# Graph kernel on one core: edge tiles gathered once into a ring of 32, and the mixing's matmuls of a batch ahead of its sums

### What is the reference?

```python
def _L1_gnn_ref(h, W1, a1, W2, a2, src, dst):
    z = einsum('ni,hoi->nho', h, W1)                  # 4 heads of 64
    e = leaky(es[src] + ed[dst]); alpha = segment_softmax(e, dst, n)
    m = segment_sum(alpha[:, :, None] * z[src], dst, n)
    z2 = elu(m.reshape(n, 256)) @ W2.T
    e2 = leaky((z2 @ a2[:256])[src] + (z2 @ a2[256:])[dst])
    return segment_sum(segment_softmax(e2, dst, n)[:, None] * z2[src], dst, n)

def _L1_mix_ref(x, w_qkv, w_out, b_out):
    q, k, v = split(x @ w_qkv, 3)                     # 8 heads of 64
    k, v = inst_norm(k), inst_norm(v)
    dots = einsum('bhnd,bhne->bhde', k, v)
    return (einsum('bhnd,bhde->bhne', q, dots) / n) @ w_out + b_out

x = x + _L1_gnn_ref(xn, ..., src, dst) + _L1_mix_ref(xn[None], ...)[0]
```

### What was edited?

In the preparation the edges' sources are also laid out by tile, each tile once (`tile_src`), beside the layout by pair. The first odds stage loads that layout and stores the residual x to DRAM. In both sums stages GpSimd gathers each tile once, 98 batches of four gathers in place of 110, into a ring of 32 tiles; VectorE finds the tile of a pair as the pair's number less its window, modulo 32, in registers, and makes the product of a batch in two instructions. Its register loads take in the windows of one batch more. GpSimd still runs at most four batches ahead of VectorE's products. The mixing's buffers of the first sums stage lie where x was, and x is loaded back once their last matmul is done. On PE the mixing's matmuls of a batch now stand ahead of the batch's sums. Semaphores that are only declared are left out of the diff.

```diff
@@ -41,6 +41,8 @@
 DEEP = 4
 NB = -(-(ET + NT - 1) // (BP * 2 * DEEP)) * 2 * DEEP
 NBR = -(-(ET + NT - 1) // BP)
+RING = 32
+NGR = ET // BP
 NP = NB * BP
 BLK = 2
 PB = NP // BLK
@@ -154,10 +156,16 @@
         df = sb("df", [PB, BLK, EW])
         dr = sb("dr", [PB, BLK, EW])
         low = sb("low", [PB, BLK, EW], I32)
+        linear = sb("linear", [NGR, BATCH * P], I32)
+        linear_f = sb("linear_f", [NGR, BATCH * P])
+        tile_src = sb("tile_src", [P, -(-NGR // DEEP) * DEEP * BATCH], I32)
         wide = sb("wide", [NT, NP], I32)
         wide_f = sb("wide_f", [NT, NP])
         pstart = ps("pstart", [P, EROWS])
         pT = ps("pT", [P, 2, 512])
+        pL = ps("pL", [P, BATCH, NGR])
@@ -183,6 +191,7 @@
                 sp.dma_start(first[:, :], k.dst_pad[:, 0:1].rearrange("a b -> b a"),
                              allow_slow_non_contiguous=True).then_inc(firsts_in, 16)
+                sp.dma_start(linear[:, :], k.src_pad[0:ET, :].rearrange("(r t) e -> r (t e)", t=BP)).then_inc(linear_in, 16)
                 sp.wait_ge(dve, 8)
                 sp.dma_start(k.win_dram.rearrange("b p -> p b"), win_i[:, :],
@@ -193,8 +202,11 @@
                 sp.dma_start(wide[:, :], k.win_dram.rearrange("b p -> (b p)").partition_broadcast(NT)).then_inc(wide_in, 16)
                 sp.wait_ge(rows_kept, 5)
                 sp.dma_start(k.rows_dram.rearrange("(q p) w e -> p q w e", q=BLK), k.rows[:, :, :, :]).then_inc(rows_out, 16)
+                sp.wait_ge(tile_src_ready, 2)
+                sp.dma_start(k.tile_src_dram, tile_src[:, :]).then_inc(tile_src_out, 16)
                 sp.wait_ge(rows_out, 16)
                 sp.wait_ge(x_in, 32)
+                sp.wait_ge(tile_src_out, 16)
             @block.gpsimd
             def _(pool):
@@ -266,6 +278,9 @@
                 dv.tensor_copy(k.rows[:, :, 1, :], dr[:, :, :]).then_inc(rows_kept, 1)
                 dv.wait_ge(low_ready, 1)
                 dv.tensor_copy(k.rows[:, :, 0, :], low[:, :, :]).then_inc(rows_kept, 1)
+                dv.memset(tile_src[:, NGR * BATCH:], 0).then_inc(tile_src_ready, 1)
+                dv.wait_ge(linear_in, 16)
+                dv.tensor_copy(linear_f[:, :], linear[:, :]).then_inc(linear_ready, 1)
                 dv.wait_ge(wide_in, 16)
                 dv.tensor_copy(wide_f[:, :], wide[:, :]).then_inc(wide_ready, 1)
                 dv.wait_ge(wide_ready, 1)
@@ -275,6 +290,8 @@
                     for n, to in enumerate((k.rel, k.src)):
                         pairs = to[:, b * PB * SUB:(b + 1) * PB * SUB].rearrange("p (i s) -> p s i", s=SUB)
                         dv.tensor_copy(pairs, pT[:, n, b * EW:(b + 1) * EW].rearrange("p (s i) -> p s i", s=SUB)[:, :, 0:PB]).then_inc(dve, 1)
+                dv.wait_ge(linear_turned, BATCH)
+                dv.tensor_copy(tile_src.rearrange("p (r c) -> p c r", c=BATCH)[:, :, 0:NGR], pL[:, :, :]).then_inc(tile_src_ready, 1)
             @block.tensor
             def _(pe):
@@ -288,6 +305,9 @@
                         for m in range(SUB):
                             pe.transpose(pT[:, n, b * EW + m * P:b * EW + m * P + PB], rows[:, b, m * P:(m + 1) * P],
                                          k.ident[0:PB, 0:PB]).then_inc(turned, 1)
+                pe.wait_ge(linear_ready, 1)
+                for m in range(BATCH):
+                    pe.transpose(pL[:, m, :], linear_f[:, m * P:(m + 1) * P], k.ident[0:NGR, 0:NGR]).then_inc(linear_turned, 1)
 def normalise(dv, g, source, s, t):
@@ -513,6 +533,40 @@
         pool.wait_ge(s.rows_in[u], 16 * BATCH * len(range(u, NBR, DEEP)))
+def tile_gather(pool, k, t, s, table, rows_free):
+    assert ET % BP == 0 and RING - (NT - 1) >= BP * DEEP and RING % (BP * DEEP) == 0
+    HALVES, TURNS = -(-NGR // DEEP), RING // (BP * DEEP)
+
+    def index_load(half, u):
+
+        pool.sem_inc(s.fence, 1)
+        pool.tensor_copy(t.index[:, u, :], k.src[:, bass.ds(half * DEEP * BATCH, DEEP * BATCH)]).then_inc(s.index_ready, 1)
+
+    def run(half, turn, count, more):
+        u = turn % 2
+        pool.wait_ge(s.index_ready, half + 1)
+        for n in range(count):
+
+            after(pool, rows_free, half * DEEP + n - DEEP + 1)
+            if n == DEEP - 1 and more:
+                index_load(half + 1, 1 - u)
+            pool.sem_inc(s.fence, 1)
+            for m in range(BATCH):
+                at = n * BATCH + m
+                pool.indirect_dma_start(t.rows[:, turn * DEEP * BATCH + at, :], None, table,
+                                        bass.IndirectOffsetOnAxis(ap=t.index[:, u, at:at + 1], axis=0)).then_inc(s.rows_in[n], 16)
+
+    def steps(i):
+        for turn in range(TURNS):
+            run(TURNS * i + turn, turn, DEEP, True)
+    index_load(0, 0)
+    loop(pool, (HALVES - 1) // TURNS, steps)
+    for half in range((HALVES - 1) // TURNS * TURNS, HALVES):
+        run(half, half % TURNS, min(DEEP, NGR - half * DEEP), half + 1 < HALVES)
+    for u in range(DEEP):
+        pool.wait_ge(s.rows_in[u], 16 * BATCH * len(range(u, NGR, DEEP)))
+
+
 def edge_near(ac, b, u, k, t, s):
@@ -580,14 +634,14 @@
         dv.tensor_tensor(into, into, t.p_sum[:, c:c + 1, 0:width], ALU.add).then_inc(s.added, 1)
-def edge_loop(eng, slot, k=None, ahead=0, until=NBR // DEEP):
+def edge_loop(eng, slot, k=None, ahead=0, until=NBR // DEEP, both=0):
     def steps(i):
         first = i * DEEP + ahead
         missing = -first if isinstance(first, int) and first < 0 else 0
-        windows = [None] * BP * missing + (list(windows_of(eng, k, first + missing, DEEP - missing)) if k else [None] * BP * DEEP)
+        windows = [None] * BP * missing + (list(windows_of(eng, k, first + missing, DEEP + both - missing)) if k else [None] * BP * DEEP)
         for u in range(DEEP if not isinstance(i, int) else min(DEEP, NBR - i * DEEP)):
-            slot(i * DEEP + u, u, i, windows[u * BP:(u + 1) * BP])
+            slot(i * DEEP + u, u, i, windows[u * BP:(u + 1 + both) * BP])
     loop(eng, until, steps)
     for i in range(until, -(-NBR // DEEP)):
         steps(i)
@@ -1584,15 +1638,22 @@
         HK, W, PAIRS = self.HK, self.W, self.PAIRS
         self.w = sb("mix_w", [P, KC, W])
-        self.xT = sb("mix_xT", [P, KC, P])
+        spare = self.k.x.rearrange("p t c -> p (t c)")
+
+        def piece(at, count, **split):
+            at, count = at * 256, count * 256
+            (name, size), = split.items()
+            return spare[:, at:at + count].rearrange(f"p ({name} n) -> p {name} n", **split)
+        self.xT = piece(24, 1, c=KC)
         self.small = [sb(f"mix_{name}", [P, HK]) for name in ("total", "mean", "var", "vareps", "root", "rstd", "factor")]
-        self.centred = sb("mix_centred", [P, HK, DM])
-        self.square = sb("mix_square", [P, HK, DM])
-        self.kv = sb("mix_kv", [P, W])
-        self.zeros = sb("mix_zeros", [P, 512])
-        self.sums = sb("mix_sums", [P, PAIRS, P])
-        self.wq, self.wo = [sb(f"mix_w{name}", [P, PAIRS, C]) for name in ("q", "o")]
-        self.inner = sb("mix_inner", [P, PAIRS, C])
+        self.centred = piece(0, 4, h=HK)
+        self.square = piece(4, 4, h=HK)
+        self.kv = spare[:, 8 * 256:12 * 256]
+        self.zeros = spare[:, 12 * 256:14 * 256]
+        self.sums = piece(14, 2, c=PAIRS)
+        self.wq, self.wo = piece(16, 4, c=PAIRS), piece(20, 4, c=PAIRS)
+        self.inner = piece(4, 4, c=PAIRS)
+        self.x_in = sem("mix_x_in")
         self.banks = ps("mix_banks", [P, W])
         self.dots = ps("mix_dots", [P, PAIRS, P])
         self.loaded, self.xT_ready, self.projected = sem("mix_loaded"), sem("mix_xT_ready"), sem("mix_projected")
@@ -1610,6 +1671,9 @@
         sp.dma_start(self.wq[:, :, :], self.a["w_mixq"].rearrange("(c p) n -> p c n", p=P)).then_inc(self.loaded, 16)
         sp.dma_start(self.wo[:, :, :], self.a["w_mixout"].rearrange("(c p) n -> p c n", p=P)).then_inc(self.loaded, 16)
         sp.wait_ge(self.loaded, 80)
+        sp.wait_ge(self.whole_psum, 1)
+        sp.dma_start(self.k.x.rearrange("p t c -> p (t c)"), self.k.x_dram).then_inc(self.x_in, 16)
+        sp.wait_ge(self.x_in, 16)
     def vector_start(self, dv):
         dv.memset(self.zeros[:, :], 0.0).then_inc(self.zeroed, 1)
@@ -1842,6 +1907,11 @@
                             after(sp, distance_ready, b - DEEP + 1)
                         sp.dma_start(cast[:, u, :, :, :], k.rows_dram[bass.ds(b * BP, BP), :, :].partition_broadcast(P)).then_inc(cast_in[u], 16)
                 loop(sp, NB // DEEP, steps)
+                if first:
+                    sp.dma_start(k.src[:, 0:NGR * BATCH], k.tile_src_dram[:, 0:NGR * BATCH]).then_inc(tile_src_in, 16)
+                    sp.dma_start(k.x_dram, k.x.rearrange("p t c -> p (t c)")).then_inc(x_out, 16)
+                    sp.wait_ge(tile_src_in, 16)
+                    sp.wait_ge(x_out, 16)
             @block.gpsimd
             def _(pool):
@@ -2084,7 +2154,7 @@
         sb, ps, sem = scope(nc, ctx, f"sums{H}")
         t, s = Core(), Core()
```

(26 more changed lines are left out.)

### What did one profiled run look like?

One profiled execution on the slowest core, in us unless ns is written; L12 is line 12 of the kernel. 1 busy time (PEld: TensorE's weight loads), 2 busy tenths in 40 slices (PEclk: granted clock), 3 DMA queues, 4 the chain that ended last, 5 costly groups with the idle time before them and its releaser, 6 DMA issues. The chain is left out here.

```text
span 4539.9 us, 64822 instructions
## 1 busy us (share of the span) xinstructions
PE 3259.1 (72%) x17445; PEld 2344.1 (52%) x17446; DVE 2304.4 (51%) x3995; ACT 1544.8 (34%) x3523; POOL 1604.7 (35%) x1581
## 2 busy tenths in 40 slices
PE   5888787669978879999868566666545666641993
PEld 2466666338856657777657344444343444431662
DVE  3588888875542212222359765555574444351333
ACT  1344444105532212222249444444103444420330
POOL 1177777000001100000000377777006777724004
PEclk9999999889989989999965688888656676755996
DMA  3366666110020000000025233333262333352113
GB/s 117 127 190 193 189 193 192 55 38 13 6 79 1 0 1 1 0 0 0 5 84 176 91 94 93 91 90 93 70 223 84 100 100 100 101 172 90 55 59 105
DMA packets 194938, 393.76 MB, mean 87 GB/s; under 512 B 35481, under 2 KB 96136, under 8 KB 194824
## 3 DMA queue, kind: packets, MB, share of 16 engines
q0 software_dynamic: 82432, 244.34, 18.7%
q1 hardware_dynamic: 112424, 148.40, 10.0%
HBM read 344.22 MB, written 48.79 MB: 87 GB/s over the span
## 5 line engine op out<-in xcount | busy, mean ns | idle before, releaser
L502 POOL DMA_INDIRECT sums_rows<-z_table,sums_index x880 | 923.4, 1049 | 261.5 <-issue 251.0
L568 PE MATMUL sums_p_sum<-sums_weighted,sums_hot 128*128 128x260 f32 (+1 forms) x1760 | 584.7, 491 | 440.7 <-DVE sums_weighted L2136 382.3
L568 PEld LDWEIGHTS sums_p_sum<-sums_weighted,sums_hot 128*128 128x128 f32 x1760 | 416.9, 246 | 596.7 <-issue 506.9
L502 POOL DMA_INDIRECT attend_first_rows<-kv_table,attend_first_index x440 | 452.1, 1028 | 130.8 <-issue 125.5
L2136 DVE TENSOR_TENSOR sums_weighted<-sums_rows,second_odds 128x1024 f32<-128x1024 f32 x220 | 270.2, 1228 | 410.1 <-DMA sums_rows<-z_table,sums_index 210.1
L557 PE MATMUL attend_first_p_look<-first_node,attend_first_hotT 128*128 x888 | 227.1, 400 | 125.4 <-DVE attend_first_product L667 124.8
L521 ACT ACTIVATE sums_distance<-kept_lane,edges_rel 128x128 f32<-128x128 f32 x888 | 283.3, 389 | 3.1 <-PEq L124 1.7
L1375 ACT ACTIVATE experts_act<-experts_pW,experts_offset,experts_scale 128x640 f32<-128x640 f32 x160 | 141.4, 884 | 409.3 <-PE experts_pW L1422 409.3
L1337 DVE SCALAR_TENSOR_TENSOR experts_y<-experts_pS,experts_gate,experts_y 128x256 f32<-128x256 f32 x200 | 96.8, 484 | 348.0 <-PE experts_pS L1446 348.0
L557 PEld LDWEIGHTS attend_first_p_look<-first_node,attend_first_hotT 128*128 128x128 f32 x888 | 163.9, 194 | 188.1 <-issue 169.1
L2023 PE MATMUL odds_banks<-odds_es_parts,odds_hots 128*128 128x100 bf16 (+1 forms) x2688 | 183.6, 231 | 96.2 <-DVE odds_hots L1871 60.5
(11 more groups left out here) (413 smaller groups left out, 6037.7 us busy)
## 6 DMA issues: line engine op xcount, KB each, us to landing
odds_cast<-rows_dram SPq DMA_DIRECT2D x224, 256.0 KB
sums_rows<-z_table,sums_index POOLq DMA_INDIRECT x880
mix_qkv<-project_first_outs SPq DMA_DIRECT2D x25, 384.0 KB, 2.5
slots<-route_zeros SPq DMA_DIRECT2D x60, 128.0 KB
slot_experts_rows<-slots SPq DMA_DIRECT2D x60, 128.0 KB
results<-slot_experts_y SPq DMA_DIRECT2D x58, 128.0 KB
attend_first_rows<-kv_table,attend_first_index POOLq DMA_INDIRECT x440, 3.7
kv_table<-project_first_outs SPq DMA_DIRECT2D x25, 256.0 KB, 2.0
```

The costliest lines, as they stand in the source:

```text
L502: pool.indirect_dma_start(t.rows[:, n, m, :], None, table, bass.IndirectOffsetOnAxis(ap=t.index[:, u, at:at + 1], axis=0)).then_inc(s.rows ...
L568: ins = pe.matmul(t.p_sum[:, u % 2 * BP + m, 0:width], t.hot[:, u % DEEP, c, :], t.weighted[:, u % 2, c, 0:width], start=n == 0, stop=n == ...
```

### How fast was the old version?

| | |
|---|---|
| time, median of 3 runs | 4554.81 us (4551.16 to 4564.52) |
| time of the profiled execution | 4541.79 us |
| span of the profile | 4539.9 us |
| PE busy | 3259.1 us, 72% |
| VectorE (DVE) busy | 2304.4 us, 51% |
| ScalarE (ACT) busy | 1544.8 us, 34% |
| GpSimd (POOL) busy | 1604.7 us, 35% |
| gathers of both sums stages, L502 | 880, 923.4 us busy, 261.5 us idle before them |
| products of both sums stages, L2136 | 220 of 1228 ns, 270.2 us |
| matmuls of the sums, L568 | 1760 of 491 ns, 584.7 us |

### Faster or slower?

Faster: a run takes 1.1% less time than it did.

The changed kernel takes 4501.85 us (median of 4 runs, 4497.89 to 4516.61) against 4553.58 us before: a ratio of 0.989, 95% interval 0.9874 to 0.9905, 51.7 us faster. Forecast were 4494 us, a gain of 61 us on the 4554.8 us known then.

The account below looks back on a forecast made before the run. Gathers were taken to bound the second sums stage, VectorE's window loads and waits for PE the first. Dropped gathers 28 us, plus 40 us in the first stage, less 7 us of costs, gave 61 us: 4494 us, range 4450 to 4545 us.

Parts of the forecast that it names:

- The first stage is bound by VectorE and PE, the second by the gathers.: Both sums stages: gathers bound the second at 5.2 us a batch; in the first VectorE waited for no row.
- The order and the costs of the ring bring the first stage's main part from 22.9 to 21.3 us for four batches, 40 us.: First sums stage: 2.8 us of VectorE's wait goes, about 1.2 us returns per four batches; 40 us over 24.5 groups.
- their shorter length, 1.27 us with issue in place of 1.43 us: First sums stage: 1.27 us a gather used for the gathers' floor, where 1.43 us was read from the profile.
- the forecast's limit of 20.3 us: First sums stage, main part: the gathers' own floor for four batches, 16 x 1.27 = 20.3 us.
- What the ring gives back: First sums stage: two more window loads, register arithmetic and the split product cost about 1.2 us per four batches.
- 48 gathers fewer are not 63 us a stage, since only batches 98 to 109 run without; they fall from 5.2 to 4.0 us, 14 us a stage, 28 us together.: Ends of both sums stages: 12 batches without gathers fall to what PE and VectorE need, 4.0 us; 28 us together.
- The second stage's main part does not change.: Second sums stage before batch 98: four gathers a batch stay, and no gain was counted there.
- 4 us in the preparation, 3 us for the reload of x.: Costs set against the gain: last transpose and store in the preparation, 4 us; reload at the first stage's end, 3 us.

### Why was the prediction right, and where its sizes were off?

The forecast was 61 us less, 4494 us; measured were 51.7 us less, 4501.9 us. The main cause is PE's order in the first sums stage: with nothing but the mixing's matmuls moved ahead of the batch's sums the kernel took 4511.8 us, 39.5 us less than its own runs of the kernel before, and that stage fell from 634.1 to 591.4 us. VectorE no longer waits there for the mixing's matmuls, 44.1 us in 350 us before; it starts its products when rows land, and with that the mean gather fell from 1116 to 1004 ns. The ring adds about 10 us on top (4511.8 to 4501.9 us, with intervals that overlap), and it does so as a difference of two larger effects: the first stage grows again from 591.4 to 599.2 us, the second shrinks from 584.4 to 564.8 us. With the ring and the old order the kernel took 4565.9 us, 14.6 us more than without any change.

Step by step:

- **The first stage is bound by VectorE and PE, the second by the gathers.** Right, though in the first the gathers were close behind (22.9 us for four batches beside 23.1 us). With the order alone VectorE's wait behind the mixing vanished and it began to wait for rows, 48.3 us in 350 us; the second stage did not move (584.7 and 584.4 us).
- **The order and the costs of the ring bring the first stage's main part from 22.9 to 21.3 us for four batches, 40 us.** Right on the wait that goes; 33.6 us in size (554.7 to 521.1 us). One link is missing, and that it held is luck: before the change GpSimd never waited for VectorE in this stage, and its own gathers and issue already took 22.9 us for four batches. So hardly any gain was to be had there unless the gathers became shorter, and the forecast took their shorter length, 1.27 us with issue in place of 1.43 us, without a reason. They did become shorter, since the new order also moved the starts of VectorE's products (the section on the hardware has the figures). The order alone reached 20.9 us; the forecast's limit of 20.3 us left out that gathers are held under VectorE's products, which makes a mean of 1004 ns and not 950. What the ring gives back was put at 1.2 us and is 0.8 us against that pace: the longest window load, in which VectorE takes the windows of four batches into registers, grew from 3.6 to 5.1 us, and part of it is time in which rows would have been waited for.
- **48 gathers fewer are not 63 us a stage, since only batches 98 to 109 run without; they fall from 5.2 to 4.0 us, 14 us a stage, 28 us together.** The reading of the loop was right, and this is the term that was mis-sized. From the last node tile of the mixing to the end, the second stage went from 65.4 to 52.3 us, 13.1 us; the first went from 62.9 to 60.2 us, only 2.7 us. Together they are 15.8 us, not 28. From the first to the last product of these twelve, a batch went from 5.2 to 4.1 us in the second stage, but only from 4.8 to 4.5 us in the first. Two things were missed. Before the change the first stage came to its end with rows already gathered ahead, since VectorE and PE were its limit, so its last ten batches took 49.7 us and not the 53.4 us of the second. And once no gather is left, the window loads stand bare, 5.1 us for four batches, and VectorE waits up to 2.9 us for PE's sums. Measured from the kernel with the order alone, in which the first stage's last stretch took 69.8 us and the second's 67.4 us, the dropped gathers brought more than was forecast: 57.0 and 45.3 us where rows were read at a fixed place by one product, 34.9 us less.
- **The second stage's main part does not change.** Missed to the good: 505.5 to 497.8 us, 7.7 us. Its gathers became shorter, 1002 to 980 ns: with the product in two instructions at fixed places they took 1027 ns, since 56 of some 225 gathers started 0.71 to 1.04 us into a pair of products, in its second half, and in the changed kernel none did.
- **4 us in the preparation, 3 us for the reload of x.** The preparation ends 3.0 us later; the reload costs nothing. It lands 10.2 us after its issue, while the stage still has 19.8 us to run (3145.4 to 3165.2 us).

The ledger: 33.6 + 15.8 + 7.7 - 3.0 = 54.1 us, beside 51.7 us measured. The rest is at the stages' starts, 1.4 us in the first and 0.9 us in the second; that PE now makes the mixing's first matmuls ahead of the first sums would do it, but this was not tried by itself.

The reload and the late end of the preparation, in the profile after (issue of the DMAs; then the first transfer of the next stage, which stood at 36.2 us before):

```profile
kept_x<-x_dram SPq DMA_DIRECT2D x1, 3200.0 KB, 10.2
...
39.12 0.83 SPq L394 DMA_DIRECT2D project_first_w<-in_w_first_dram  x2
```

The end of the first stage after: three batches in a row without a wait for rows, and then the window load (VectorE's other rows are left out):

```profile
3139.28 1.29 DVE L2209 TENSOR_TENSOR sums_weighted<-sums_rows,second_odds 128x512 f32<-128x512 f32 x2
...
3142.98 1.29 DVE L2209 TENSOR_TENSOR sums_weighted<-sums_rows,second_odds 128x512 f32<-128x512 f32 x2
...
3148.19 1.29 DVE L2209 TENSOR_TENSOR sums_weighted<-sums_rows,second_odds 128x512 f32<-128x512 f32 x2
...
3155.47 1.29 DVE L2209 TENSOR_TENSOR sums_weighted<-sums_rows,second_odds 128x512 f32<-128x512 f32 x2 [5.08 <-issue]
```

How the addressing of the ring weighs: with rows read at a fixed place by one product for each batch, so without finding the tile that a pair needs, and everything else of the change kept, the kernel took 4478.0 us; with two products at fixed places 4499.7 us; with the ring's tile arithmetic 4501.9 us. So dropping the gathers was worth 33.8 us on top of the order (4511.8 to 4478.0 us, with the 3 us of the preparation paid), and the way in which VectorE finds and reads the tiles takes 23.9 us of it back.

### What carries over to other kernels?

When two engines wait for each other in turn, first put the work that needs nothing new in front of the work that waits; a cut in the other engine's load shows only after that. Fewer transfers in a loop that still paces one transfer to one step bring their gain only where the loop runs without them, and there the step's own costs, such as register loads, stand bare. An addressing scheme that saves traffic should be priced by its instructions on the engine that reads, and by what those instructions do to their neighbours.

### What did the runs show of the hardware?

**Gathers held by VectorE.** In these traces a gather of GpSimd that starts 0.08 us or more into a VectorE product of two SBUF operands does not run until that instruction is within about 0.14 us of its end. In the kernel before, the gather that starts 0.67 us into a product took 1.37 us, and a later one, which starts under an addition that reads PSUM, took the plain 0.95 us (GpSimd's rows first, then VectorE's):

```profile
3005.78 1.37 POOL L502 DMA_INDIRECT sums_rows<-z_table,sums_index  x1 [0.30 <-issue]
...
3008.70 0.95 POOL L502 DMA_INDIRECT sums_rows<-z_table,sums_index  x1 [0.30 <-issue]
```

```profile
3005.11 1.22 DVE L2136 TENSOR_TENSOR sums_weighted<-sums_rows,second_odds 128x1024 f32<-128x1024 f32 x1
...
3008.59 0.43 DVE L580 TENSOR_TENSOR edges_sums<-edges_sums,sums_p_sum 128x260 f32 x1 [2.27 <-PE sums_p_sum L568]
```

The Trainium skill, page "SBUF — State Buffer", section "Who interferes with whom", says that a VectorE instruction with two inputs in SBUF contends with a GpSimd instruction that reads SBUF (a gather reads its indices there), and that one with a single SBUF input is not in the way; section "Summary: rules for kernel authors" of the same page says that the later of the two is blocked until the first is done. The trace agrees, with 1.37 us under the product and 0.95 us under the addition, but for the last 0.14 us of the product, in which the gather already runs. One case lies on the edge: from 2700 to 3050 us nine gathers start 0.02 or 0.03 us after a product by the profile. They took 0.95 us, and their products 1.27 to 1.29 us in place of 1.22 us; which of the two was issued first the profile does not show. The mixing's product of two SBUF operands holds gathers in the same way: 15 gathers that start about 0.88 us into it took 0.21 to 0.22 us more than 0.95 us.

**The hold depends on when the product starts.** The mean gather of the first stage was 1116 ns before and 1004 ns with PE's order alone, with the same products of 1.2 us in both. From 2700 to 3050 us, 39 of 245 gathers before started 0.08 to 0.38 us into a product and lost 0.70 to 1.04 us each, 35 us together. With PE's order alone none started there: 17 started within 0.04 us of the product and lost nothing, 50 started 0.77 us or later into it and lost 0.12 to 0.33 us.

**Halving the product did not help.** It made the gathers of the second stage longer, 1003 to 1020 ns with nothing else changed and 1004 to 1027 ns where the rows were read at fixed places, and with it the kernel took 14.6, 11.4 and 21.7 us more in three pairs that differ in it alone. In the first stage with the old order it did shorten them, from 1116 to 993 ns, but there VectorE and PE set the pace, and GpSimd only waited 28.6 us in 350 us for them.
